# A decoder layer on one core: the order of work at the end of a pipelined round is changed on four engines

**Trace summary.** One profiled execution on the slowest core, in us unless ns is written; L12 is line 12 of the kernel. 1 busy time (PEld: TensorE's weight loads), 2 busy tenths in 40 slices (PEclk: granted clock), 3 DMA queues, 4 the chain that ended last, 5 costly groups with the idle time before them and its releaser, 6 DMA issues.

```text
span 379.2 us, 8929 instructions
## 1 busy us (share of the span) xinstructions
PE 367.8 (97%) x3382; PEld 332.1 (88%) x3382; DVE 290.3 (77%) x569; ACT 220.0 (58%) x399; POOL 161.3 (43%) x137
## 2 busy tenths in 40 slices
PE   8999998999999999999999999999989999999994
PEld 7889897998999899899899989988877889989893
DVE  4686898799689879979978996898576578483745
ACT  5998579556557445564645644666555355572640
POOL 1023122755474475456547447435533092240403
PEclk9999999999999999999999999999999999999999
DMA  7747110010011011001000103100000001010011
GB/s 244 226 155 279 29 57 2 29 55 2 10 26 49 0 28 55 0 28 55 0 0 28 55 0 112 57 2 2 0 3 2 2 0 57 1 54 3 1 57 55
DMA packets 9320, 17.25 MB, mean 45 GB/s; under 512 B 1360, under 2 KB 3792, under 8 KB 8912
## 3 DMA queue, kind: packets, MB, share of 16 engines
q1 hardware_dynamic: 9296, 16.92, 13.3%
HBM read 14.82 MB, written 2.10 MB: 45 GB/s over the span
## 4 chain that ended last, share of the span: by engine, by line
PE 78%; DVE 9%; ACT 5%; POOL 4%; issue 2%; DMA 1%; POOLq 0%; SPq 0%; DVEq 0%; ACTq 0%
PE bank L489 17%; PE bank L642 11%; PE bank L649 10%; PE bank L429 7%; PE bank L574 5%; PE bank L591 4%; PE bank L386 4%; PE bank L480 3%; PE bank L347 2%; PE bank L462 2%; PE bank L443 2%; PE bank L446 2%; PE bank L444 2%; PE bank L419 1%; PE bank L582 1%
## 5 line engine op out<-in xcount | busy, mean ns | idle before, releaser
L1639 POOL TENSOR_TENSOR rr<-rvar,Half 128x24 f32<-128x24 f32 x8 | 33.4, 4171 | 20.0 <-DVE rvar L1350 20.0
L1153 ACT ACTIVATE hid<-bank,B 128x512 f32<-128x512 f32 x32 | 22.0, 687 | 30.2 <-PE bank L642 29.8
L1343 DVE TENSOR_TENSOR work_c<-bank,Mask 128x512 f32<-128x512 f32 x48 | 30.3, 684 | 8.5 <-PE bank L574 8.5
L649 PE MATMUL bank<-W2h,hidh 128*128 128x256 f32 x128 | 36.4, 284 | 0.1
L649 PE MATMUL bank<-W2h,hidl 128*128 128x256 f32 x128 | 35.9, 280 | 0.0
L649 PE MATMUL bank<-W2l,hidh 128*128 128x256 f32 x128 | 35.8, 280 | 0.0
L1195 DVE TENSOR_TENSOR hidl<-hid,hidh 128x512 fp32r<-128x512 f32 x32 | 22.6, 720 | 17.0 <-ACT hidh L1155 16.9
L642 PE MATMUL bank<-x2Th,W1h 128*128 128x512 f32 x64 | 25.8, 403 | 0.0
L912 ACT ACTIVATE x<-x1b,nmB,rsB 128x256 f32<-128x256 f32 x16 | 8.7, 593 | 29.1 <-POOL nmB L1626 29.1
L649 PEld LDWEIGHTS bank<-W2h,hidh 128*128 128x128 f32 x128 | 24.0, 188 | 1.8 <-issue 0.9
L642 PE MATMUL bank<-x2Th,W1l 128*128 128x512 f32 x64 | 25.2, 394 | 0.0
(11 more groups left out here) (242 smaller groups left out, 1321.3 us busy)
## 6 DMA issues: line engine op xcount, KB each, us to landing
work_c<-in_x_feat SPq DMA_DIRECT2D x8, 256.0 KB, 3.1
cT<-in_c_feat SPq DMA_DIRECT2D x8, 256.0 KB, 2.9
xres<-in_x_tok SPq DMA_DIRECT2D x8, 256.0 KB, 2.7
W<-in_w SPq DMA_DIRECT2D x2, 1024.0 KB, 6.1
xTp<-in_x_feat SPq DMA_DIRECT2D x7, 256.0 KB, 2.7
out_rows<-xo SPq DMA_DIRECT2D x3, 512.0 KB, 2.7
work_b<-in_rope SPq DMA_DIRECT2D x1, 1024.0 KB, 5.7
out_rows<-xo SPq DMA_DIRECT2D x4, 128.0 KB, 1.9
```

The source lines that it names most:

```text
L649: last = mm(down_out(n, t), h[:, f % HR, t * P:(t + 1) * P], w, start=f == 0 and m == 0 and (t % 2 == 0 or not whole), stop=f == NF - 1 an ...
L1153: activation(hid[:, f % HR, :], bank[up_bank(n, f)][:], ACT.Gelu, bias=B1[:, f:f + 1]).then_inc(s_h, 1)
L1343: v.tensor_tensor(quarters(Sb[n % RS], 4), quarters(bank[banks[n % len(banks)]][:], 4), causal_four, ALU.mult).then_inc(s_Sb, 1)
L1639: g.tensor_tensor(rr[:, 0:EARLY], rvar[:, 0:EARLY], Half[:, 0:EARLY], ALU.pow).then_inc(s_rr, 1)
```

**Old kernel.**

| | before |
|---|---|
| time, median of 3 | 380.65 us (380.48 to 381.6) |
| the profiled execution | 381.07 us, span 379.2 us |
| TensorE matmul busy | 367.8 us, 97% |
| VectorE busy | 290.3 us, 77% |
| ScalarE busy | 220.0 us, 58% |
| GpSimd busy | 161.3 us, 43% |
| granted TensorE clock | 0.998 over the span |

**Reference program.**

```python
# A: gated slot attention
q, k, v = swish(x @ Wq), swish(x @ Wk), x @ Wv
f = log_sigmoid(x @ Wf) / 8;  s = 1 - exp(f)
hk = hk * exp(f) + k s;  p = softmax(q hk / 8)
hv = hv * exp(f) + s v;  o = p hv
x = layernorm(x + (o * rsqrt(mean(o * o) + eps) * g) @ Wo)
# B: retention over the context
q, k, v = xpos(x @ W_Q), xpos(ctx @ W_K, downscale), ctx @ W_V
ret = (q k^T * decay_mask) v
ret = (ret - mean) / sqrt(var + eps)      # over each head's 16 features
x = layernorm(x + (ret * silu(x @ g_w.T + g_b)) @ out_w.T + out_b)
# feed-forward
x = layernorm(x + gelu(x @ w1 + b1) @ w2 + b2)
```

**Change tried.** TensorE runs `a_decay(p)` and `b_retT(b, 4)` directly behind the second sums and ahead of both projections. ScalarE runs `a_gains(p)` directly behind `b_retT`. VectorE does the keys' rope products ahead of the residual and their sum behind the mask; at the round's end it does the key gains ahead of both swishes, and both swishes ahead of the lower part of onT. GpSimd does the last 8 columns of the retention's root behind the first 24, in the same round, not in the next.

```diff
@@ TensorE, step
                     b_sum(b, UNITS[1])
                 if late:
                     b_k(a, 5)
+                else:
+                    a_decay(p)
+                if b is not None:
+                    b_retT(b, 4)
                 if p is not None:
                     p_qk(p, 5, Wk2, s_kp)
                     p_qk(p, 6, Wq2, s_qp)
-                if b is not None:
-                    b_retT(b, 4)
                 if late:
                     ffn_up(0, 0)
                 a_onT(a)
@@
                 else:
-                    a_decay(p)
                     b_k(a)
                     a_project(a)
@@ ScalarE, step
                     b_retT(b)
                 if p is not None:
-                    p_tanh(p, 5, s_kp, s_thk, s_q, p)
+                    a_gains(p)
                 if late:
                     b_v(a, 0)
                 if b is not None:
                     b_square(b, 4)
                 if p is not None:
+                    p_tanh(p, 5, s_kp, s_thk, s_q, p)
                     p_tanh(p, 6, s_qp, s_thq, s_k, p + 1)
                 if a is not None:
                     a_onT(a)
-                if p is not None:
-                    a_gains(p)
@@ VectorE, rope_k and step
             def rope_k(i):
                 b_rope(i, bank[7], s_bkp, kc, ks, 1, s_kcs, s_kxTp, s_Stp)
-                b_rope_sum(i, s_kcs, kx, kc, ks, s_kx)
@@
                 if b is not None:
+                    rope_k(b)
                     a_residual(b)
                 if a is not None:
                     a_mask(a)
                 if b is not None:
-                    rope_k(b)
+                    b_rope_sum(b, s_kcs, kx, kc, ks, s_kx)
@@
                 if a is not None:
                     a_normed(a)
-                if p is not None:
-                    p_swish(p, 5, s_thk, kTs, s_k)
                 if b is not None and not late:
                     b_norm(b)
+                if p is not None:
+                    a_keys(p)
+                    a_keys_next(p)
+                    p_swish(p, 5, s_thk, kTs, s_k)
+                    p_swish(p, 6, s_thq, qTs, s_q)
                 if late:
                     b_rope(a, bank[5], s_bkp, kc, ks, 1, s_kcs, s_kxTp, s_Stp)
                 if a is not None:
                     split_bank(onT, 3, s_onTh, a, s_onT)
...
-                if p is not None:
-                    p_swish(p, 6, s_thq, qTs, s_q)
                 if late:
                     b_norm(b)
-                if p is not None:
-                    a_keys(p)
-                    a_keys_next(p)
@@ GpSimd, step
                 if c is not None:
-                    b_norm2(c)
                     b_gated(c)
@@
                 if b is not None:
                     b_norm(b)
+                if not late:
+                    b_norm2(b)
```

**Outcome.** Slower: a run takes 3.3% more time than it did.

The kernel after takes 394.63 us, median of 4 runs (391.26 to 395.06), against 381.12 us before (4 runs, 380.48 to 382.0): ratio 1.0333, 95% interval 1.0307 to 1.0359. It is slower by 13.5 us; 386.3 us had been forecast, with a range up to 389.3. The profiled execution took 394.25 us with a span of 392.4 us.

The account below looks back on a forecast made before the run. TensorE was taken to set the loop's time, each late operand costing its full delay. Six waits of 1.0 us made 6 us of loss, against 0.3 us of gain allowed in all: 386.3 us predicted, range 382.3 to 389.3.

Parts of the forecast that it names:

- The late operand: Round's end: lower half of onT ends about 202.8 us, output projection due near 201.8, so TensorE waits some 1.0 us.
- What a round loses: Output projection in each round: TensorE's wait for the lower half of onT, some 1.0 us.
- Six equal rounds: Step ahead of the loop and its five rounds: the same wait in each, 6 x 1.0 = 6 us.
- Rope ahead of the residual fills idle time of VectorE: VectorE, keys' rope products moved up: uses idle time; with the earlier root, 0.3 us of gain in all.
- the forecast of the other side: Scores, logits, rgT projection: small gaps close, some 0.3 us a round, lower split on time; 379.2 us; faster by over 0.3%: 0.09.

**Why the prediction had the right direction and too small a size.**

**Main cause.** The new order at the end of each round puts the lower half of onT, which the output projection of attention needs, behind the key gains, the keys' swish, the queries' tanh and the queries' swish. TensorE, on which the time of the loop lies, waits for it in the five rounds of the loop and in the step ahead of it. With onT put ahead of the queries' tanh and swish and all else left as changed, the kernel took 387.4 us instead of 394.6: 7.2 us of the 13.5 us. The second cause is the rope ahead of the residual: with it put back behind the mask the kernel took 389.7 us, 5.0 us less. With both edits it took 382.7 us against 381.4 for the kernel before. All but 1.3 us is thereby accounted for.

**The late operand: right.** The prediction followed the new lists of ScalarE and VectorE from row to row and had the lower half of onT end at 202.8 us, in the times of the trace before, against a need at 201.8. It ended at 202.76. The chain of operations that the profile shows is the one that was forecast, the tanh buffer shared by keys and queries in its middle.

**What a round loses: 1.24 us, not 1.0.** A round of the loop grew from 31.93 to 33.17 us. The wait itself was 1.00 us, as forecast; the term was too small because a stream of matmuls that is broken also pays for its new start. The 12 of the output projection take 1.68 us after a wait and 1.41 to 1.42 us inside an unbroken run of 24, and the sum left out this 0.26 us. By the starts in the timeline, 0.16 us of it is that the first of them used to start at 201.67, and not at the 201.8 of the forecast, and 0.10 us that the second now follows 0.22 us behind the first, and not 0.12. The Trainium skill, page "TensorE: Matmul & The Clock Gate", sections "Single matmul latency" and "Back-to-back issue gap", puts a lone bf16 matmul of N columns at (398 + N)/2.4 ns and one in a stream at N/2.4 + 2.5 ns; for 256 columns the difference is an estimate of 0.16 us. The trace has the same direction and more, 0.26 us.

**Six equal rounds: wrong for the first.** The step ahead of the loop was taken as another round at 1.0 us, and it lost 5.6 us. With the rope put back its loss was 1.7 us (33.82 us against 32.10), as its wait for the lower half of onT was 1.8 us and not 1.0.

**"Rope ahead of the residual fills idle time of VectorE": the step that failed.** The prediction expected the keys' rope products, moved ahead of the residual, to cost nothing. In a round of the loop VectorE does wait there for the output projection. In the step ahead of the loop it has no idle time at that place: it comes out of splitting weights and is the late engine. There the two rope products delay residual and mask by 1.2 us, and TensorE's idle time before the first logits grows from 0.66 to 1.86 us. The prediction allowed 0.3 us of gain for this and the earlier root together; with only the rope put back the kernel was 5.0 us faster, so its new place cost that much.

**The granted clock: not in the prediction at all.** Behind that idle time the granted clock went from 1.00 to 0.50 (2.4 to 1.2 GHz) and stayed there for six to seven microseconds. With that gap filled by matmuls the clock stayed at 1.00 there in the profiled run and at 0.996 over the span in all four, and the kernel took 391.7 us, though its logits came later still. One of four runs of the changed kernel kept its clock (0.997 over the span) and took 391.3 us; the others took 394.3 to 395.1, so the fall costs 3.0 to 3.8 us, which is most of the rope's share. The rest is the later mask, and 0.4 us behind the loop. Even without the fall the time would have lain above the range, whose end was 389.3. The Trainium skill, the same page, section "What's actually happening", says that the default state is throttled and activity releases the throttle; by that rule idle time on TensorE costs more than its length, and the gap filled with useless work agrees.

**The gains that the forecast of the other side hoped for: absent.** It had the early gains and the early root close small gaps of TensorE, some 0.3 us a round. No such gain shows. With both causes removed and these parts left in, the kernel is slower than before, at 1.0046 (1.0029 to 1.0064), as the lower half of onT still just misses its projection in each round: 24 matmuls that took 2.84 us take 3.10 us. That makes 1.3 us in the five rounds. In the profiled executions another 0.3 us lie in the step ahead of the loop and 0.3 us behind it, and the start was 0.3 us shorter; these were not taken apart.

**What to carry to other kernels.**

When one engine sets the time, follow every operand that it needs through the new lists of the engines that make it, shared buffers included: what an operation costs by being moved up is the delay of all that now stands behind it. Do this also for the rounds outside the loop, where another engine can be the late one. And do not leave a matmul to arrive a moment before its operand: a miss of about 0.1 us cost 0.26 us a round, and one idle stretch of 1.86 us cost 3.0 to 3.8 us more through the clock.

**What the runs showed of the hardware that was not expected.**

The granted clock fell to half after a single idle stretch of 1.86 us on an engine that was busy 95% of the span, and 0.66 us in the same place never showed it: the clock of the span was 0.996 to 0.999 in the ten runs of the kernel before. With the long stretch it fell in three of four, four of four and four of five runs of three kernels (clock of the span 0.984 to 0.989), so the same idle time does not always bring it: with the rope's new place alone, the profiled run had 1.88 us of idle time there and its clock stayed at 1.00. What decides between those runs stays open.
